# Two of eight experts: computing each expert only for the tokens routed to it

### What is the reference?

```python
logits = x_flat @ gate_w.T                       # 8 experts
probs = jax.nn.softmax(logits.astype(jnp.float32), axis=-1)
top_w, sel = jax.lax.top_k(probs, TOP_K)         # TOP_K = 2
top_w = top_w / jnp.sum(top_w, axis=-1, keepdims=True)
combine = jnp.sum(jax.nn.one_hot(sel, E, dtype=top_w.dtype) * top_w[..., None], axis=1)
h = jax.nn.gelu(jnp.einsum('th,ehf->tef', x_flat, W1) + b1[None], approximate=False)
y = jnp.einsum('tef,efh->teh', h, W2) + b2[None]
out = jnp.einsum('teh,te->th', y, combine)
sh = jax.nn.gelu(x_flat @ sW1 + sb1, approximate=False)
out = out + sh @ sW2 + sb2
```

### What was edited?

The shared layer still runs over all tokens, now in 16 tiles of 128 tokens, while all eight experts' weights are loaded (SP issues seven expert loads at once) and prepared one after the other; afterwards all eight stay in SBUF as float16 halves (`memory`, eight places and one spare). Meanwhile `route` on VectorE works out for each token and each of its two choices a row number in a list ordered by expert, each expert's part rounded up to whole tiles of 128: at most 39 tiles (`SLOT_TILES`). GpSimd writes each token's row (256 numbers, its weight, its goal) to that place in HBM (`slots`) by indirect DMA, 32 in all. Then the 39 tiles are read back one by one, transposed on TensorE, and computed with the expert of that tile, whose number TensorE loads into a register that is part of the weights' addresses. Results go by indirect DMA, 39 in all, to `pairs` in HBM, two rows per token. `expert_closing` reads the pairs, adds both and the biases on TensorE, and adds the residual; it now loads the next stages' weights.

Rows of `slots` that no token takes must hold a valid goal, so `differential_block` fills `slots` first: a store of zero rows (39 tiles x 128 rows x 258 numbers) and one of the goals. The instruction streams of the stage are unrolled.

```diff
+                sp.wait_ge(ph.blank_set, 1)
+                sp.dma_start(slots.rearrange("(j p) r -> p j r", p=P), blank[:, :].unsqueeze(1).to_broadcast([P, SLOT_TILES, ROW])
+                             ).then_inc(ph.blanked, 16)
+                sp.wait_ge(ph.blanked, 16)
+                sp.dma_start(slots.rearrange("(j p) r -> p j r", p=P)[:, :, GOAL_AT:ROW], nowhere[:, :].unsqueeze(2),
...
+                for x in range(E):
+                    load(x)
+                sp.wait_ge(ph.part2_ready, E)
+                load(E)
+                for k in range(2):
+                    sp.wait_ge(rows_sent[k], 16 * CHOICES * NT // 2)
+                sp.wait_ge(ph.x2_ready, NT)
+                sp.wait_ge(ph.rows_copied, NT)
+                for j in range(SLOT_TILES):
+                    if j >= 4:
+                        sp.wait_ge(outs_sent[j % 2], 16 * (j // 2 - 1))
+                    sp.dma_start(tile_rows[:, j % 4, :], slots[j * P:(j + 1) * P, :]).then_inc(ph.tile_loaded[j % 4], 16)
...
+                def hidden(n, w1):
+
+                    pe.wait_ge(ph.x2_ready, n + 1)
+                    for m in range(FC):
+                        if n >= 2 and m % 4 == 0:
+                            pe.wait_ge(ph.gelu_done, FC * (n - 2) + m + 4)
+                        for i, (pw, px) in enumerate(((0, 0), (1, 0), (0, 1))):
+                            for c in range(DC):
+                                last = pe.matmul(h_ps[:, n % 2, m, :], w1(pw, c * FF + m * P, P), xparts[:, n % 2, px, c, :],
...
+                for n in range(ALL + 1):
+                    if n < NT // 2:
+                        turn_rows(2 * n)
+                        turn_rows(2 * n + 1)
+                    if n == NT:
+                        output_turned(n - 1)
+                    if n >= NT - 1 and n + 1 < ALL:
+                        turn_tile(n + 1)
+                    if n < NT:
+                        hidden(n, shared)
+                    elif n < ALL:
+                        if n == NT:
+                            pe.wait_ge(ph.part2_ready, E + 1)
+                            pe.wait_ge(ph.tiles_known, 1)
+                        home[n % 2] = pe.value_load(owner[0:1, n - NT:n - NT + 1], min_val=0, max_val=E - 1)
+                        hidden(n, lambda pw, at, size: halves[:, bass.ds(home[n % 2], 1), 2 * pw * W_HALF + at:2 * pw * W_HALF + at + size
+                                                              ].squeeze(1))
+                    if n < NT and n % 2 == 1:
+                        turn_tops(n // 2 + 1)
+                    if 1 <= n < NT:
+                        output_turned(n - 1)
+                    if n < NT and n % 2 == 1:
+                        spread_tops(n // 2 + 1)
+                    if n > NT:
+                        output(n - 1, lambda pw, at, size: halves[:, bass.ds(home[(n - 1) % 2], 1), (2 * pw + 1) * W_HALF + at:
...
+                def part1(x):
+                    act.wait_ge(ph.scales_ready, x + 1)
+                    if 1 <= x < E:
+                        act.wait_ge(ph.part2_ready, x)
+                    if x == E:
+                        act.wait_ge(ph.out_ready, NT)
...
+                for n in range(ALL):
+                    if n == NT:
+                        act.wait_ge(ph.table_ready, E)
+                    if n < NT // 2:
+                        copy_rows(2 * n)
+                        copy_rows(2 * n + 1)
+                    if n + 1 < NT or NT <= n + 1 < ALL:
+                        first_half(n + 1)
+                    for k in range(2):
...
+                        for m in range(4 * k, 4 * k + 4):
+                            act.activation(hf[:, m, :], h_ps[:, n % 2, m, :], ACT.Gelu, bias=low(n)[:, m:m + 1],
+                                           scale=low(n)[:, FC:FC + 1]).then_inc(ph.gelu_done, 1)
...
+                    if n < NT and n % 2 == 1 and n // 2 + 1 < E:
+                        part1(n // 2 + 1)
+                    if n == NT - 1:
+                        part1(E)
...
+                scales(0)
+                route()
+                part2(0)
+                second_half(0)
+                for n in range(ALL + 1):
+                    if n + 1 < ALL:
+                        second_half(n + 1)
+                    if n < ALL:
+                        for k in range(2):
+                            dve.wait_ge(ph.h1_ready, 2 * n + k + 1)
+                            dve.scalar_tensor_tensor(out=hparts[n % 2][:, 1, 4 * k:4 * k + 4, :], in0=hf[:, 4 * k:4 * k + 4, :],
...
+                    if n < NT and n % 2 == 1:
+                        reduce_tops(n // 2 + 1)
+                    if n >= 1:
+                        take_out(n - 1)
+                    if n < NT and n % 2 == 0:
+                        find_tops(n // 2 + 1)
+                    elif n < NT:
+                        scales(n // 2 + 1)
+                        part2(n // 2 + 1)
...
+                for t in range(NT):
+                    row = rows_out[:, t % 2, :, :]
+                    if t >= 2:
+                        pool.wait_ge(rows_sent[t % 2], 16 * CHOICES * (t // 2))
...
+                    for k in range(CHOICES):
+                        pool.indirect_dma_start(slots, bass.IndirectOffsetOnAxis(ap=slot_u[:, k, t:t + 1], axis=0), row[:, k, :], None
+                                                ).then_inc(rows_sent[t % 2], 16)
...
+                for j in range(SLOT_TILES):
+                    pool.wait_ge(ph.out_taken, NT + j + 1)
+                    pool.indirect_dma_start(pairs, bass.IndirectOffsetOnAxis(ap=tile_rows[:, j % 4, GOAL_AT:GOAL_AT + 1].bitcast(U32), axis=0),
+                                            yrow[:, j % 2, :], None).then_inc(outs_sent[j % 2], 16)
...
+                for g in range(B):
+                    sp.dma_start(both[:, g, :, :, :].rearrange("p t k d -> p t (k d)"),
+                                 pairs[CHOICES * g * T:CHOICES * (g + 1) * T, :].rearrange("(t p k) d -> p t (k d)", p=P, k=CHOICES)
+                                 ).then_inc(ph.tile_loaded[g], 16)
+                scan.load(sp, io)
+                linear.load(sp, io)
```

More of the change, by code:

```diff
@@ new lines, in expert_stream @@
+        owned = carve(SLOT_TILES, E)
+        logits = place = carve(NT, E)
+        best = carve(NT, 8)
+        step_at = shaped(best.rearrange("p a b -> p (a b)"), E, NT)
+        index = carve(NT, 8, dt=U32)
+        totals = carve(NT, E)
+        below = carve(P)
+        chosen = carve(NT, E)
+        diff = carve(4, NT)
+        wg = carve(DC, E)
+        goals = carve(NT, CHOICES, dt=I32)
+        slot_f = carve(CHOICES, NT)
+        slot_u = carve(CHOICES, NT, dt=U32)
+        indexf = carve(NT, 2)
@@ new lines, in output @@
+                def output(n, w2):
+                    pe.wait_ge(ph.out_taken, n - 1)
+                    for m in range(FC):
+                        if m % 4 == 0:
+                            pe.wait_ge(ph.h2_ready, 2 * n + m // 4 + 1)
+                        for i, (pw, px) in enumerate(((0, 0), (1, 0), (0, 1))):
+                            last = pe.matmul(y_ps[:, n % 2, 0:D], hparts[n % 2][:, px, m, :], w2(pw, m * D, D),
+                                             start=(i == 0 and m == 0), stop=(i == 2 and m == FC - 1))
+                    last.then_inc(ph.out_ready, 1)
@@ L1786, in scales @@
[L1786 to L1788 removed]
+                    step(dve.tensor_tensor(undo[:, 0:1], tops[:, 0:1], tops[:, 3:4], ALU.mult))
+                    dve.tensor_scalar(own[:, FC:FC + 1], undo[:, 0:1], PART_TOP ** -2, None, ALU.mult)
+                    step(dve.scalar_tensor_tensor(out=undo[:, 1:2], in0=undo[:, 0:1], scalar=float(D), in1=tops[:, 2:3],
+                                                  op0=ALU.mult, op1=ALU.add))
```

619 lines of the change are left out of this document (349 added, 270 removed).

### What did one profiled run look like?

The page is one execution under the profiler, slowest core; times in us unless marked ns, Lnnn a source line. Parts: engine busy times, 40 slices in busy tenths (PEclk is TensorE's granted clock), DMA queues, the critical chain, the costliest instruction groups (busy, mean ns, idle before and its releaser), DMA issues. The chain is left out here.

```text
span 4269.3 us, 110662 instructions
## 1 busy us (share of the span) xinstructions
PE 3699.0 (87%) x45113; PEld 2321.5 (54%) x45113; DVE 2231.9 (52%) x8488; ACT 1627.4 (38%) x4205; POOL 521.7 (12%) x234
## 2 busy tenths in 40 slices
PE   7894858989999569999999768899999989999899
PEld 3322522223323246656656434447888888888566
DVE  6214545555554144444444654445777767777554
ACT  3474533554555115554555321123222222222222
POOL 0000003666667200000000000000000000000000
PEclk8687979999999669999999889996555555555899
DMA  1000010000000110001000000010000000000000
GB/s 61 1 1 10 1 50 1 1 1 1 1 1 1 46 64 21 21 21 40 21 21 21 0 23 0 0 49 4 4 4 4 4 5 4 4 4 4 5 7 9
DMA packets 33774, 57.71 MB, mean 14 GB/s; under 512 B 5302, under 2 KB 27787, under 8 KB 32396
## 3 DMA queue, kind: packets, MB, share of 16 engines
q1 hardware_dynamic: 32882, 49.35, 3.4%
q10 hardware_dynamic: 418, 1.58, 0.1%
HBM read 48.77 MB, written 2.16 MB: 12 GB/s over the span
## 5 line engine op out<-in xcount | busy, mean ns | idle before, releaser
L1287 DVE TENSOR_REDUCE diff_mx<-diff_m_ps 128x1 f32<-128x512 f32 x512 | 330.0, 686 | 333.0 <-PE diff_m_ps L1142 333.0
L1696 PE MATMUL moe_y_ps<-moe_wparts,moe_hparts 128*128 128x256 f16 x3456 | 395.7, 273 | 16.7 <-DVE moe_hparts L1830 16.7
L1683 PE MATMUL moe_h_ps<-moe_xparts,moe_wparts 128*128 128x512 f16 x1728 | 387.1, 385 | 25.5 <-issue 15.1
L2422 PE MATMUL gru_sums<-gru_take,gru_u 128*128 128x4 f16 x12288 | 399.4, 166 | 4.2 <-issue 3.7
L2422 PE MATMUL gru_sums<-gru_keep,gru_u 128*128 128x4 f16 x12288 | 399.6, 166 | 2.4 <-DVE gru_keep L2492 2.3
L1696 PEld LDWEIGHTS moe_y_ps<-moe_wparts,moe_hparts 128*128 128x128 f16 x3456 | 332.2, 98 | 82.0 <-DVE moe_hparts L1830 36.8
L2422 PEld LDWEIGHTS gru_sums<-gru_keep,gru_u 128*128 128x128 f16 x12288 | 370.5, 104 | 3.9 <-issue 2.8
L2422 PEld LDWEIGHTS gru_sums<-gru_take,gru_u 128*128 128x128 f16 x12288 | 367.6, 104 | 4.4 <-issue 3.8
L1743 ACT ACTIVATE moe_hf<-moe_h_ps,moe_b,moe_hscale 128x512 f32<-128x512 f32 x288 | 224.2, 779 | 366.4 <-PE moe_h_ps L1683 366.4
L1244 ACT ACTIVATE diff_probs<-diff_s_ps 128x512 f32<-128x512 f32 x512 | 277.9, 594 | 221.7 <-PE diff_s_ps L1136 221.7
L2422 PE MATMUL gru_sums<-gru_rh,gru_u 128*128 128x4 f16 x6144 | 278.9, 170 | 83.5 <-DVE gru_rh L2487 48.5
(11 more groups left out here) (410 smaller groups left out, 5589.8 us busy)
## 6 DMA issues: line engine op xcount, KB each, us to landing
moe_raw<-in_L_ffn_W SPq DMA_DIRECT2D x18, 1024.0 KB, 6.7
lora_w<-in_L_cond_w_R SPq DMA_DIRECT2D x1, 4096.0 KB
stream_b<-in_x SPq DMA_DIRECT2D x4, 512.0 KB, 10.4
hyp_wf<-in_L_cond_w_f SPq DMA_DIRECT2D x2, 1024.0 KB, 8.4
stream_b<-in_xT SPq DMA_DIRECT2D x1, 2048.0 KB, 13.3
moe_raw<-in_L_ffn_sW SPq DMA_DIRECT2D x2, 1024.0 KB, 6.2
tree_win<-in_L_ffn_W_in_T SPq DMA_DIRECT2D x1, 2048.0 KB, 7.6
tree_wout<-in_L_ffn_W_out_T SPq DMA_DIRECT2D x1, 2048.0 KB, 15.8
```

The costliest lines, as they stand in the source:

```text
L1287: dve.tensor_reduce(mx[:, i % 2, kt, at:at + 1], m_ps[:, m % 3, :], X_AXIS, ALU.max).then_inc(ph.maxes_ready, 1)
L1683: last = pe.matmul(h_ps[:, m % RING, :], w1p(k, pw)[:, c, m * P:(m + 1) * P], xparts[:, px, c, g * T:(g + 1) * T], start=(j == 0 and c == ...
L1696: last = pe.matmul(y_ps[:, g % 2, t, :], hparts[:, g % 2, px, m, t * P:(t + 1) * P], w2p(k, pw)[:, m, :], start=(j == 0 and m == 0), stop= ...
L2422: last = pe.matmul(sums[:, par, g, m * B:(m + 1) * B], part[:, g, c, m * P:(m + 1) * P], state[:, c * B:(c + 1) * B], start=False, stop=(l ...
```

### How long did it take before?

| | us |
|---|---|
| median of three runs | 4251.3 (4242.78 to 4259.96) |
| the profiled execution, its time | 4271.07 |
| its span, first to last instruction | 4269.3 |
| TensorE busy in the span | 3699.0 (87%) |
| VectorE busy | 2231.9 (52%) |
| ScalarE busy | 1627.4 (38%) |
| GpSimd busy | 521.7 (12%) |
| mean granted TensorE clock | 0.807 |

### Did it help?

The edit saved 6.0% of the run time.

The changed kernel takes **4001.0 us**, the median of 4 runs (3999.2 to 4001.3); the kernel before, on the same chip, 4255.6 us (4242.8 to 4267.2). The ratio is 0.9402, 95% interval 0.9373 to 0.943: 6.0% faster. Forecast was 3960, range 3860 to 4180. The profiled executions went from 4269.3 us of span to 3999.2, 270.1 less, where the sum had 291.

What follows compares the result with a forecast made beforehand. TensorE's work was taken to bound the expert stage: 882 us replaced by 41 + 204 + 291 + 25 = 561, 321 saved, 30 lost, so 291 off the median 4251.3 gives 3960 us, range 3860 to 4180.

Steps and rivals of the forecast that it cites:

- The main rival: Indirect DMAs: GpSimd handles 128 indices one after the other, 12.8 us each, giving 4502 us; chance of slower 0.09.
- part 4, the closing: Closing stage: loads land after some 18 us with 96 TensorE products alongside; 25 us in all.
- because the loads come late: Closing stage: named sign of a wrong forecast, a closing above 40 us caused by late loads.
- Part 3: Routed tiles: 39 tiles at 7.25 us each plus 8 us for the ends, 291 us.
- T: Routed tiles: period of one tile, taken as (W + X)/2 = 7.25 us, X being the ring's 7.7 us.
- W: Routed tiles: TensorE's time per tile, register steps, expert number's load and transposes together, 6.8 us.
- a ring of 7.7: Routed tiles: with four tile buffers, take_out, scatter, landing and next load must fit one iteration, 7.7 us.
- the register steps: Routed tiles: one register step per matmul for its address, 76 ns a matmul, 5.4 us for 72.
- the rival with two register steps: Routed tiles: two register steps per matmul, 125 ns each, giving 4083 us; within TensorE slower, chance 0.20.
- Part 2: Shared layer: 16 tiles while eight experts are prepared, 24 us per two tiles, 204 us in all.
- free: Shared layer: scatters of rows ride along at no cost up to 3 us each, 1.1 us taken.
- Part 5: Differential block's start: SP waits for the 5.15 MB store before the barrier, 30 us lost.

Runs made afterwards that it cites:

- e1: Against the changed kernel, the closing adds pairs and bias in token rows on VectorE, leaving TensorE 32 transposes and 16 bias products; 3953.7 us.
- e9: Against the changed kernel, six tile buffers in place of four and nothing else; 4001.6 us, routed tile period 7.20 us.
- e3: Against the changed kernel, routed tiles use a fixed expert address, with no expert number loaded and four buffers kept; 3934.8 us, period 6.18 us.
- e8: Against the changed kernel, fixed expert address, no expert number loaded, and six tile buffers in place of four; 3916.6 us, period 5.38 us.
- e8b: Against the changed kernel, fixed expert address and six tile buffers, the expert's number still loaded per tile but unused; 3924.2 us, period 5.37 us.
- e7: Against the changed kernel, one token tile's rows turned, copied and scattered in each of 16 shared steps, not two in the first eight; 3996.1 us.
- e5: Against the changed kernel, each row scattered a second time into scratch, 64 indirect DMAs in the shared part in place of 32; 4018.1 us.
- e2: Against the changed kernel, SP's wait for the 5 MB blank store and the second store moved behind the barrier; 3979.0 us.

### Why was the prediction right, and where it was wrong?

**Right in its sign and its large terms.** Preparation 41.1 against 41, routed part 291 against 291, and the removal of the old stage was told from its rows. The main rival did not come: an indirect DMA of 128 rows takes 0.96 us on GpSimd where it is undisturbed, against the taken 1.1. The Trainium skill, GPSIMD Engine Reference, Performance pitfalls for Q7 kernels, gives some 102 cycles for each small read, from which 10.9 us had been estimated; no run here bears that out for these scatters.

**The step that failed: part 4, the closing.** 77.3 us against 25, the one large miss. The term was mis-sized, not forgotten: 96 products at 0.115 us, from 32 transposes in 3.69 us, or twice that at half clock, 11 to 22 us that were to run along with the loads. The closing does run at clock 0.50. But a transpose is one record, and 16 of them take 3.57 us here, 0.22 each; a float32 product is two, as the kernel before already shows (64 records for 32 products, L1546 in the earlier trace rows), and in the closing each of a product's records takes 0.31 us (six in 1.88). 60 us over 96 products is 0.62 us each, 2.7 times even the half-clock price, and 60 us do not fit beside 18 us of loads. e1 shows it: 38.4 us go with the products. Why such a record is dearer than a transpose's is not shown. Ahead of them 8.8 us lie between the last scatter's issue and the first instruction (2050.0 to 2058.8): its landing (2.4 us in the median of the 39) and the end of one block and the start of the next, which the forecast had put into the 8 us behind part 3 and into these 25. Above 40 us "because the loads come late" had been named as the sign of being wrong; it was above 40, and not for the loads. Why the clock stays at half through 66 us with TensorE busy 94% is not shown; the next stage's first float32 products, 512 columns wide, start 0.85 us apart and then go to 0.43 (granted clock 0.57 from 2128 to 2133 us, 1.00 from 2133 to 2140).

**Part 3, right for a wrong reason.** T = 7.25 us was forecast as the mean of W = 6.8 and a ring of 7.7. Measured is 7.25, but TensorE with the register in its addresses makes it alone: e9 rules out the ring, e3 and e8 show it below, at 6.2 or less. That the two numbers agree is luck: two errors met. The ring was too long: in the tile above it is 5.2 us from take_out to the next load's landing (1905.12 to 1908.36, and 2.0), in place of 7.7. And the register steps were too cheap: 48 hidden matmuls with a register in the address take 4.22 us from the first one's start to that of the output (1904.95 to 1909.17), 88 ns each, against 76 forecast and 125 in the rival with two register steps. The text had named over 80 ns as a sign of being wrong, and that sign showed. The sign that it had named for the ring, transposes that wait some 0.5 us for each tile's load, did not show; TensorE's waits for loads from 1774 to 2050 us (in total, times, longest):

```profile
PE moe_x_ps L1680 <- DMA stream_a<-expert_slots: 0.7, 1, 0.7
```

The expert's number, 1.0 us in W, costs nothing by itself (e8b). And the mean was no rule: in these kernels the larger of the two counts.

**Part 2.** 189 us against 204. TensorE's step of 128 columns is 56 ns at clock 1.00, as taken from the line: 48 hidden matmuls in 2.68 us from their start to that of the output (1671.80 to 1674.48, e7 above), of which the listed 2.84 hold the last one's length as well. By the Trainium skill, TensorE: Matmul & The Clock Gate, Back-to-back issue gap, it would be about 81 ns, and here it is not. VectorE does wait for part1 once in two tiles, 3.96 us, and steps without scatters take 20.04 us (24 forecast; the 48 matmuls at half clock that were counted in are the hidden ones, not the output). Steps with scatters take 22.7 us, so "free" was wrong (e5, e7), and the sign named for it, copy_rows waiting for rows sent, shows with an issue of 0.96 us already, far below 3. One step takes 26.5 us, and most of what it has more is not the scatters (last section). So the 15 us between 204 and 189 are a difference: shorter steps on one side, costs that the sum did not have on the other.

**Part 5.** 21 us against 30, and it was the wait alone (e2). The store had landed at 643.5, where 650 had been worked out, and the 4 us added for its small pieces were not needed.

**The offset.** 21 us of the 41 between 3960 and 4001 are the parts (52 in the closing, against 15 and 9 the other way and 7 in the rest). The other 20 are the step from the profiled execution's 4271 down to the median 4251: that median was of three runs of a kernel whose runs here lie between 4242 and 4276, and the changed kernel's four lie within 2 us of each other, at the level of its profiled one.

### What carries over to other kernels?

Price a small closing stage by its own instructions: records for each product, at the clock that such a stage gets, not by the cheapest row of the same shape; here a "tail" was worth more than the wait that had been worried over. Where two limits stand side by side (an engine's time and a ring of buffers), take the larger, and test each by removing it: the right total proved nothing about either. And ask of every shortened wait what moves into the half-clock stretch behind TensorE's idle gap.

### What did the runs show that was not expected?

**A register in the address costs TensorE 1.83 us for 72 matmuls**, 34% on a tile that is otherwise 5.37 us; most of it falls on the 128-column ones (48 of them take 4.22 us from start to start in the tile above, and 2.68 in e8).

**VectorE and GpSimd end together.** In the one long step (26.5 us) operations of VectorE swell. From the timelines of the changed kernel, VectorE and then GpSimd:

```profile
1658.61 0.99 DVE L1847 SCALAR_TENSOR_TENSOR moe_undo<-moe_undo,moe_tops 128x1 f32<-128x1 f32 x1
...
1659.90 0.83 DVE L1851 TENSOR_TENSOR moe_undo<-moe_undo,moe_tops 128x1 f32<-128x1 f32 x1
```

```profile
1658.50 1.09 POOL L2009 TENSOR_TENSOR moe_table<-moe_table,scan_w 128x429 f32<-128x429 f32 x1
1659.73 1.00 POOL L2006 TENSOR_TENSOR scan_w<-lin_wqkv,moe_lows 128x429 f32<-128x429 f32 x1
```

A one-column operation of 0.15 us takes 0.99 and ends at 1659.60, GpSimd's at 1659.59; the next pair ends at 1660.73 on both. Operations with one input beside them keep their 0.15 to 0.17 us, but for one that takes 0.28. The Trainium skill, SBUF — State Buffer, SBUF: two separate sides, says that a VectorE operation with two SBUF inputs and a GpSimd operation that reads SBUF exclude each other for a whole instruction; the trace agrees. These GpSimd instructions (L2006, L2009) are the sums of the tiles' table, which wait behind the last rows and then run four pairs in a row. Five operations of VectorE are 3.3 us longer in this step than in the one before, and the step is 3.8 us longer. So it is this, and not the scatters, that makes it long; with the sums later, in e7, it takes 20.04 us.
